# Weaving one half's feed-forward part into the other half's attention loop

### What does this kernel compute?

```python
x = x + tanh(g_xattn[0]) * attention(layernorm(x), ctx)        # 16 heads of 8, causal mask, softmax
x = x + tanh(g_ffn[0])   * bit_ffn(layernorm(x))               # down(quant(silu(gate(xq)) * up(xq)))
x = x + tanh(g_xattn[1]) * strided_attention(layernorm(x), ctx)
x = x + tanh(g_ffn[1])   * moe(layernorm(x))                   # 16 experts of 64, top 2, and a shared expert

def _act_quant(x):
    scale = 127.0 / jnp.clip(jnp.max(jnp.abs(x), axis=-1, keepdims=True), 1e-05)
    return jnp.clip(jnp.round(x * scale), -128.0, 127.0) / scale

# strided attention: Q, K, V are projections of the hidden states and of the context
idx = jnp.arange(H)[:, None] + stride * jnp.arange(m)[None, :]
scores = einsum('bhqd,bhkd->bhqk', Q, K[idx]) * scaling
out = einsum('bhqk,bhkd->bhqd', softmax(scores), V[idx])
```

### Which lines change?

All sequences now use banks 0 to 3 for the first scores and, after the maxima are taken, for the transposed ones. Banks 4 and 5 thus serve the other work: layer 1's key and value products, which now stand at sequences 3 and 4, and half 0's feed-forward steps, whose first two and the beginning of the third now stand among attention sequences 5 to 7. Each feed-forward step has one bank for gate and transposed hidden values, and one for up and down. The lists of all engines have a new order, and `gate_up` and `ffn` are each cut in two. Quantizing half 1's input (`x_quantize(1)`) moves behind layer 1's normalization of half 0. After the attention loop there were 89 `keep_busy` matmuls, and there are now 95.

```diff
         def job_bank(m):
 
-            if m >= J_RAW:
-                return bank[5 if m == J_RAW else 0]
             return bank[4 + m % 2]
 
         def score_pair(n, p):
 
-            return 2 if n >= SPLIT else p
+            return p
...
         def maxima_apart(n, p):
 
-            return 2 * n + p < 2 * SPLIT - 1
+            return True
...
         def down_bank(n):
 
-            return bank[7 if n >= HALF else 6 + n % 2]
+            return bank[7 if n >= HALF else 5]
...
         def gate_bank(n):
 
-            return bank[4 if n >= HALF else 1 + n % 2]
+            return bank[4]
 
         def up_bank(n):
 
-            return bank[5 if n >= HALF else 3 + n % 2]
+            return bank[5]
 
         def hT_bank(n):
 
-            return bank[7 if n >= HALF else 5]
+            return bank[7 if n >= HALF else 4]
...
-        SPLIT = 3
...
             def ffn_residual(n):
                 dve.wait_ge(sm["f_yp"], n + 1)
+                dve.wait_ge(sm["f_hstep"], STEPS2 * (n + 1))
                 V.scalar_tensor_tensor(tok(x_all, n), down_bank(n)[:, 0:D], f_ah[:, n, 3:4], tok(x_all, n),
                                        ALU.mult, ALU.add).then_inc(sm["f_res"], 1)
 
...
-            def ffn(n, before2):
+            def ffn_product(n):
 
                 u = n % 2
-                at = lambda k: STEPS2 * n + k
                 dve.wait_ge(sm["f_up"], n + 1)
                 dve.wait_ge(sm["f_silr"], n + 1)
                 V.scalar_tensor_tensor(f_h[:, u, :], up_bank(n)[:, :], f_deq[:, 1, bass.ds(n, 1)], f_sil[:, u, :],
                                        ALU.mult, ALU.mult).then_inc(sm["f_hr"], 1)
+
+            def ffn_scale(n):
+
+                at = lambda k: STEPS2 * n + k
                 dve.wait_ge(sm["f_hr"], n + 1)
-                V.tensor_reduce(f_ah[:, n, 0:1], f_h[:, u, :], AX.X, ALU.max,
+                V.tensor_reduce(f_ah[:, n, 0:1], f_h[:, n % 2, :], AX.X, ALU.max,
                                 apply_absolute_value=True).then_inc(sm["f_hstep"], 1)
                 dve.wait_ge(sm["f_hstep"], at(1))
                 V.tensor_scalar(f_ah[:, n, 1:2], f_ah[:, n, 0:1], QMIN, 1.0 / 127.0, ALU.max, ALU.mult)\
                     .then_inc(sm["f_hstep"], 1)
                 dve.wait_ge(sm["f_hstep"], at(2))
                 V.reciprocal(f_ah[:, n, 2:3], f_ah[:, n, 1:2]).then_inc(sm["f_hstep"], 1)
-                if before2:
-                    ffn_residual(n - 2)
-                    ffn_stats(n - 2)
                 V.tensor_scalar(f_ah[:, n, 3:4], f_ah[:, n, 1:2], fdown[:, 0:1], None,
                                 ALU.mult).then_inc(sm["f_hstep"], 1)
...
+            heads_out(4)
+            dve.wait_ge(sm['w_deq'], 1)
+            ffn_product(0)
+            ffn_scale(0)
             top(6, 0)
-            heads_out(4)
             split_max(6, 0)
-            top(6, 1)
             dve.wait_ge(sm['x_bo'], 2)
             residual(4)
+            top(6, 1)
             split_max(6, 1)
-            x_normalize(0)
+            ffn_residual(0)
+            ffn_stats(0)
+            ffn_product(1)
+            ffn_scale(1)
+            heads_out(5)
...
             layer_stats(4, 4 // HALF)
-            layer_stats(5, 5 // HALF)
+            layer_stats(5, 1)
+            ffn_product(2)
+            ffn_scale(2)
             heads_out(6)
             dve.wait_ge(sm['a_on'], 7)
             dve.wait_ge(sm['a_y'], 7)
             heads_out(B - 1)
             residual(B - 2)
-            dve.wait_ge(sm['w_deq'], 1)
-            dve.wait_ge(sm['ld_l'], 16)
-            ffn(0, False)
+            layer_stats(B - 2, 1)
+            ffn_residual(2)
             residual(B - 1)
-            layer_stats(B - 2, 1)
+            ffn_stats(2)
             layer_stats(B - 1, 1)
-            ffn(1, False)
             aggregate(1, 1)
-            ffn(2, True)
-            ffn(3, True)
-            ffn_residual(2)
-            dve.wait_ge(sm['f_hstep'], STEPS2 * HALF)
-            x_quantize(1)
+            ffn_product(3)
+            ffn_scale(3)
             ffn_residual(3)
-            ffn_stats(2)
             ffn_stats(3)
             aggregate(2, 0)
             layer1_normalize(2, n3, 0, 'n3r')
-            ffn(4, False)
+            x_quantize(1)
             softmax3_args(0)
-            ffn(5, False)
             softmax3_normalize(0)
-            ffn(6, False)
-            dve.wait_ge(sm['f_hstep'], STEPS2 * (HALF + 1))
+            ffn_product(4)
+            ffn_scale(4)
+            ffn_product(5)
+            residual3(0)
+            ffn_scale(5)
             ffn_residual(4)
+            layer1_normalize(3, n4, 0, 'n4r')
+            ffn_product(6)
+            ffn_scale(6)
...
+                job_bank_free(J_RAW + w)
                 if w == 0:
-                    pe.wait_ge(sm["a_mx"], 4 * B)
-                else:
-                    pe.wait_ge(sm["a_exp"], 2 * B - 1)
+                    pe.wait_ge(sm["w_mean"], 1)
...
                 pe.wait_ge(sm["k3s"], s + 1)
-                pe.wait_ge(sm["proj_out"], J_KQ[s])
+                job_bank_free(J_KQ[s])
                 mm(job_bank(J_KQ[s])[:, :], lws[:, L_WQ:L_WQ + D], kb[:, s, :],
                    start=True, stop=True).then_inc(sm["proj"], 1)
...
             def score_masks(n, p):
 
-                if n == SPLIT and p == 0:
-                    pe.wait_ge(sm["proj_out"], J_V[1] + 1)
-                    pe.wait_ge(sm["w_mean"], 1)
-                elif n >= SPLIT:
-                    pe.wait_ge(sm["a_mx"], 4 * n + 2 * p)
-                elif n:
+                if n:
                     pe.wait_ge(sm["a_exp"], 2 * (n - 1) + p + 1)
                 for j in (2 * p, 2 * p + 1):
                     add_mask(score_bank(n, j), j, maskb, slice(1, 3))
 
             def transposed_masks(n, p):
 
-                if n >= SPLIT:
-                    pe.wait_ge(sm["a_exp"], 2 * (n - 1) + p + 1)
-                else:
-                    pe.wait_ge(sm["a_mid"], 2 * n + p + 1)
+                pe.wait_ge(sm["a_mid"], 2 * n + p + 1)
...
                 for b in range(s * HALF, (s + 1) * HALF):
                     c = b - s * HALF
-                    last = nc.tensor.transpose(bank[(4, 0)[s]][:, :].bitcast(BF16)[:, c * S:(c + 1) * S],
+                    last = nc.tensor.transpose(bank[4 + s][:, :].bitcast(BF16)[:, c * S:(c + 1) * S],
                                                f_xq[:, b * D:(b + 1) * D], identb[:, :])
                 last.then_inc(sm["f_xqTp"], 1)
 
-            def gate_up(n):
-                if n == HALF:
+            def ffn_gate(n):
+
+                if n % HALF == 0:
+                    pe.wait_ge(sm["w_q"], 3)
+                    pe.wait_ge(sm["f_xqTs"], n // HALF + 1)
+                if 0 < n <= HALF:
                     pe.wait_ge(sm["f_hTs"], n)
-                if n >= HALF:
+                elif n:
                     pe.wait_ge(sm["f_silr"], n)
+                mm(gate_bank(n)[:, :], f_xqT[:, bass.ts(n, S)], fq[:, 0, :], start=True, stop=True)\
+                    .then_inc(sm["f_gp"], 1)
+
+            def ffn_up(n):
+
+                if n == 0:
+                    pe.wait_ge(sm["proj_out"], J_VO[1] + 1)
+                elif n <= HALF:
+                    pe.wait_ge(sm["f_res"], n)
+                else:
                     pe.wait_ge(sm["f_hr"], n)
-                elif n >= 2:
-                    pe.wait_ge(sm["f_silr"], n - 1)
-                    pe.wait_ge(sm["f_hr"], n - 1)
-                for m, (at, done) in enumerate(((gate_bank(n), "f_gp"), (up_bank(n), "f_up"))):
-                    mm(at[:, :], f_xqT[:, bass.ts(n, S)], fq[:, m, :],
-                       start=True, stop=True).then_inc(sm[done], 1)
+                mm(up_bank(n)[:, :], f_xqT[:, bass.ts(n, S)], fq[:, 1, :], start=True, stop=True)\
+                    .then_inc(sm["f_up"], 1)
...
                 u = n % 2
                 pe.wait_ge(sm["f_hTs"], n + 1)
-                if 2 <= n < HALF:
-                    pe.wait_ge(sm["f_res"], n - 1)
                 for c in range(4):
                     last = mm(down_bank(n)[:, 0:D], f_hqT[:, u, c * S:(c + 1) * S], fq[:, 2, c * D:(c + 1) * D],
                               start=(c == 0), stop=(c == 3))
...
+            early_scores(3, 0)
             subtract_max(2, 1)
+            y_proj(1)
+            layer1_proj(0)
+            layer1_proj(1)
             score_masks(3, 1)
+            transposed_masks(3, 0)
+            max_rows(3, 0)
             late_scores(3, 1)
-            early_scores(3, 1)
-            heads(2, 0)
-            transposed_masks(3, 0)
-            transposed_masks(3, 1)
-            early_keys(3, 1)
             early_keys(3, 0)
             late_keys(3, 0)
-            late_keys(3, 1)
-            max_rows(3, 0)
+            early_scores(3, 1)
+            subtract_max(3, 0)
+            heads(2, 0)
+            heads(2, 1)
             max_rows(3, 1)
...
+            y_proj(2)
+            heads(3, 0)
```

(300 more changed lines are left out.)

214 lines of the change are left out of this document (87 added, 127 removed).

### What did one profiled run look like?

The page is one execution under the profiler, slowest core; times in us unless marked ns, Lnnn a source line. Parts: engine busy times, 40 slices in busy tenths (PEclk is TensorE's granted clock), DMA queues, the critical chain, the costliest instruction groups (busy, mean ns, idle before and its releaser), DMA issues.

```text
span 165.4 us, 5267 instructions
## 1 busy us (share of the span) xinstructions
PE 153.3 (93%) x2206; PEld 107.3 (65%) x2215; DVE 122.9 (74%) x354; ACT 79.1 (48%) x135; POOL 42.1 (25%) x62
## 2 busy tenths in 40 slices
PE   7978999999999999996798779999999999999993
PEld 5636768778788686675485555466784774565673
DVE  6589465899999888999679878759667583745562
ACT  1346698477443367984387735448203412302110
POOL 7833809900030003894510120330003000000000
PEclk9999999999999999999999999999999999999999
DMA  4989000000000000000000000000000000100001
GB/s 128 399 294 400 11 4 6 4 6 4 4 4 4 4 4 4 4 4 0 0 0 0 4 0 0 2 0 0 4 0 0 0 0 4 65 0 0 0 0 63
DMA packets 1895, 5.92 MB, mean 36 GB/s; under 512 B 208, under 2 KB 592, under 8 KB 1744
## 3 DMA queue, kind: packets, MB, share of 16 engines
q1 hardware_dynamic: 1152, 4.01, 6.6%
q10 hardware_dynamic: 720, 1.57, 2.6%
HBM read 5.06 MB, written 0.52 MB: 34 GB/s over the span
## 4 chain that ended last, share of the span: by engine, by line
PE 69%; DVE 17%; ACT 4%; issue 3%; POOL 2%; DMA 2%; another core or an unknown queue 0%; DVEq 0%; ACTq 0%
PE banks L1482 11%; PE banks L1504 11%; PE banks L1477 11%; PE banks L1360 7%; PE banks L1289 5%; PE banks L1258 4%; PE banks L1306 2%; DMA x_all<-in_x 2%; PE banks L1339 2%; DVE ffn_work L874 2%; DVE f_ah L877 2%; POOL rstd L303 2%; PE banks L1494 2%; PE banks L1325 2%; PE banks L1296 1%
## 5 line engine op out<-in xcount | busy, mean ns | idle before, releaser
L584 ACT ACTIVATE vz<-banks 128x512 f32<-128x512 f32 x20 | 11.8, 595 | 25.5 <-PE banks L1477 17.9
L1504 PEld LDWEIGHTS banks<-ews,vz 128*128 128x128 f32 x160 | 19.7, 192 | 4.5 <-issue 3.9
L991 DVE TENSOR_TENSOR vz<-vz,banks 128x512 f32<-128x512 f32 x20 | 13.7, 685 | 11.4 <-PE banks L1494 3.3
L1482 PE MATMUL banks<-nT,ews 128*128 128x512 f32 x40 | 20.5, 597 | 0.2
L1477 PE MATMUL banks<-nT,ews 128*128 128x512 f32 x40 | 20.2, 595 | 0.1
L1504 PE MATMUL banks<-ews,vz 128*128 128x128 f32 x160 | 20.1, 275 | 0.0
L1171 PE MATMUL banks<-idle 128*128 128x256 bf16 x131 | 18.8, 293 | 1.3 <-DVE idle L994 1.2
L982 DVE TENSOR_TENSOR vz<-vz,banks 128x512 f32<-128x512 f32 x20 | 13.5, 681 | 7.3 <-PE banks L1482 5.8
L1171 PEld LDWEIGHTS banks<-idle 128*128 128x128 bf16 x131 | 13.5, 105 | 5.3 <-DVE idle L994 1.2
L512 ACT ACTIVATE pT<-banks 128x768 f32<-128x768 f32 x16 | 12.6, 810 | 7.4 <-PE banks L1339 6.9
L300 POOL TENSOR_SCALAR ve<-mv 128x4 f32<-128x4 f32 x8 | 2.0, 248 | 54.6 <-DVE mv L737 54.5
(11 more groups left out here) (178 smaller groups left out, 314.5 us busy)
## 6 DMA issues: line engine op xcount, KB each, us to landing
ews<-in_ew SPq DMA_DIRECT2D x1, 1928.5 KB, 8.5
fws<-in_fw SPq DMA_DIRECT2D x1, 768.0 KB, 8.0
cT<-in_ctxT ACTq DMA_DIRECT2D x2, 256.0 KB, 5.5
x_all<-in_x SPq DMA_DIRECT2D x2, 256.0 KB, 4.7
lws<-in_lw ACTq DMA_DIRECT2D x1, 449.0 KB, 8.5
sels<-in_sel ACTq DMA_DIRECT2D x1, 320.0 KB, 8.8
a<-in_aw ACTq DMA_DIRECT2D x1, 256.0 KB, 5.1
out_x<-x_all SPq DMA_DIRECT2D x1, 256.0 KB, 2.0
```

The source lines that it names most:

```text
L584: nc.scalar.activation(e_sil[:, k % 2, :], bank[hidden_bank(2 * k)][:, :], ACT.Silu)\
L991: V.tensor_tensor(e_h[:, u, :], e_t[:, u, :], spread_bank(spread_of(k))[:, :], ALU.mult).then_inc(sm["e_hr"], 1)
L1482: mm(bank[hidden_bank(2 * k + 1)][:, :], expert(k % NC)[1], nT4[:, k // NC, :], start=True, stop=True).then_inc(sm["e_up"], 1)
L1504: last = mm(bank[t][:, b * D:(b + 1) * D], e_h[:, u, b * S:(b + 1) * S], expert(c)[2], start=(c == 0 and (b == 0 or s == 1 and b == 2)), s ...
```

### How long did it take before?

| | |
|---|---|
| time, median of 3 runs | 167.12 us (167.03 to 167.23) |
| the profiled execution's own time | 167.12 us |
| its span in the profile | 165.4 us |
| TensorE matmul (PE) busy | 153.3 us, 93% |
| TensorE weight load (PEld) busy | 107.3 us, 65% |
| VectorE (DVE) busy | 122.9 us, 74% |
| ScalarE (ACT) busy | 79.1 us, 48% |
| GpSimd (POOL) busy | 42.1 us, 25% |
| chain that ended last | PE 69%, DVE 17%, ACT 4% |

### What was expected?

The prediction took TensorE, without slack, to bound the attention loop and VectorE the stretch behind it. Cost 8.5 us against gain 9 made about half a us faster: 166.6 us, range 163.0 to 170.2.

### Faster or slower?

The kernel now needs 4.7% more time.

The changed kernel takes 175.18 us (174.94 to 175.31, 3 runs) against 167.12 before: the ratio is 1.0472, with a 95% interval of 1.0418 to 1.0527. It is 8.06 us slower, where 166.6 us was forecast. Of the profiled execution the span is 173.3 us, 7.9 more than before.

The account below looks back on a forecast made before the run.

Parts of the forecast that it names:

- What leaves the path behind the loop: From last exp to layer 1's normalization: steps 5.5 us, waits 6, quantizing 4 estimated; 10 leave, perhaps 1 returns behind.
- TensorE is full in the loop: Attention loop: moved work lengthens it, 4.5 us for six layer 1 products, 3 us for two and a half feed-forward steps.
- Sharing the banks costs 1 us over five sequences: Attention loop: on shared score banks each sequence's scores wait for the exp before them; 1 us allowed over five sequences.
- strongest rival: Sequences 3 to 7: lockstep pairs make scores, maxima, exp the limit, TensorE stalls 0.8 us each, 169.6 us; slower overall 0.43.
- Fillers as evidence: Behind the loop: fillers go from 89 to 95, TensorE's work is only shifted, so only its idle time can shrink.

### Why was the prediction wrong?

The forecast was 166.6 us, half a microsecond faster, and the kernel takes 175.18, 8.06 us slower. The main cause is what the new arrangement does to the attention loop: with the first scores and the transposed scores on the same banks and both pairs side by side, one attention sequence takes 7.1 us from exp to exp where it took 4.75, even with all feed-forward work moved behind the loop again. For sequences 5 to 7 that is about 7 us, an estimate from the two sequences of that run that had the full clock. With the feed-forward steps inside, but their silu replaced by a plain copy so that ScalarE loads no tables there, the loop is 8.3 us longer than before (22.6 against 14.25), and this alone is more than the 7.75 us that are saved behind it. Table loads and the lower clock add 4.25 us on top. How the 2.4 us of a sequence divide between the shared banks and the order is only in part known: about 1 us belongs to the order.

- **What leaves the path behind the loop.** Expected: 10 us less from the last exp to layer 1's normalization of half 0, and perhaps 1 back behind it. Measured: 7.75 less (21.84 to 14.09), and 0.1 back. The mechanism was right and the size some 2 us too large. Quantizing half 1's input had 3.8 us of the chain before (74.15 to 77.95), as estimated, so the steps and the waits between them gave some 4 us rather than 6: one feed-forward step and the wait for the last heads, output and residual remain in full.
- **TensorE is full in the loop, so moved work lengthens it by its own matmul time.** For layer 1's products this is about right or too much: 4.5 us expected, and exp of sequence 4 comes 2.0 us later, with one more product of 1.1 us behind it. For the feed-forward steps, at 3 us for two and a half, it is too much. TensorE was busy 11.95 of 12 us before, but the new order leaves it idle for part of the time: 8.39 of 10 us busy with the steps moved behind the loop, 9.74 with them inside and without loads. Two sequences take 14.7 us with the first step and the beginning of the second inside, and 14.2 without. The third takes 7.9 us with the rest; if it too would take 7.1 without, which no run shows at the full clock, all two and a half steps cost about 1.3 us, an estimate.
- **Sharing the banks costs 1 us over five sequences.** This is the step that failed. With the sharing and the new order together a sequence grew by 2.4 us, 7.1 against 4.75. For the sharing 0.2 us a sequence had been allowed, and for the order nothing. The prediction named the mechanism as its strongest rival (both pairs in lockstep, scores, maxima and exp as the limit) but priced it at 0.8 us a sequence. The price could have been worked out from durations: an exp of 0.8 us, two rounds of maxima on VectorE at about 1 us each, masks, scores, keys, subtraction and one pair's product with the values at 0.2 to 0.8 us each, nearly all of them one behind the other once the next scores have to wait for the exp that empties their bank. A second part of it was not seen at all: before, scores of one pair and keys of the other ran on the array together (16 matmuls in 0.71 us, while 8 alone take 0.66). With the feed-forward steps behind the loop and the pairs half a sequence apart TensorE hardly waited (busy 9.86 of 10 us), and a sequence still took 7.2 us; with scores and keys put together again as well it took 6.0 to 6.2, on shared banks.
- **Table loads.** Not in the prediction. Silu among the exps makes ScalarE load a table at each turn, six times 1.28 us. The timeline of before has no load among the exps of sequences 4 to 7. Held apart from the clock they cost about 1.5 us: with more matmuls on constant data in the loop, which held the clock up, the kernel took 172.31 us, and with silu replaced by a plain copy, so that the loads were gone and the clock stayed up too, 170.76. Six such loads put into the kernel before, by a silu of one column behind the exps of sequences 4, 5 and 6, cost 2.5 us (169.43 against 166.95).
- **The clock.** Not in the prediction. In the wait for the exp behind such a load TensorE was busy 1.06 of 2 us, and the granted clock then was 0.50 for several us. With 22 more matmuls on constant data in the loop it stayed at 1.00, and the kernel took 172.31 us, 5.36 above the kernel before on the same chip instead of 8.06: about 2.7 us.
- **Fillers as evidence.** That TensorE's work is only shifted (89 matmuls on constant data behind the loop before, 95 after) was true, but from it followed only that a gain must come from idle time. It says nothing on how much idle time the loop would get.

Together: 2.7 us from the clock, 1.5 from the loads, and 3.8 that remain without both. Those 3.8 are, in the spans of the kernel before and of the kernel without loads, 2.1 more up to sequence 4, 8.3 more in sequences 5 to 7, 7.75 less behind them, 0.1 more up to the experts and 0.9 more in them (sum 3.7).

### What carries over to other kernels?

When two steps of a loop are put on the same buffers, price the longest chain through one round of the loop, from the read that frees the buffer back to the next such read, and compare it with the busy time of the fullest engine; a round takes at least the larger of the two. A busy share near 100% holds for the order that made it, and matmuls that run side by side on the array can make a full engine take more time, with the same work, in another order. Before a function is moved among others on ScalarE, list which table each one needs and count the turns.

### What was not expected of the hardware?

Six table loads of 1.28 us put into an otherwise unchanged loop cost 0.4 us each: ScalarE had been busy 4.49 of 12 us there, and most of the 7.7 us of loads lay in its idle time. A load began 0.02 us behind the instruction ahead of it, and the next instruction 0.01 us behind the load. Eight score matmuls of one pair, on two strips of 32 rows, took 0.59 us of the chain, and 16 of both pairs, on four strips, 0.62.
